# GpSimd's subtraction in a routed gated MLP made to wait for VectorE's low parts of the next step

## The chip, the cores and the metric

One core of a Trainium2 chip runs the whole program. The metric is device time in microseconds (us); the time of a kernel is the median of its runs.

## The reference

A residual block over 32 rows of 128 positions by 128 features. Each row goes through one shared gated MLP (128 to 512 and back) and through the two of eight expert MLPs that its logits choose:

```python
def _gemma_mlp(x, gate_w, up_w, down_w):
    g = jnp.einsum('bsh,hi->bsi', x, gate_w)
    u = jnp.einsum('bsh,hi->bsi', x, up_w)
    return jnp.einsum('bsi,ih->bsh', jax.nn.gelu(g, approximate=True) * u, down_w)
...
rw = jax.nn.softmax(router_logits, axis=-1)
w, sel = jax.lax.top_k(rw, 2)
w = w / w.sum(axis=-1, keepdims=True)
...
out = sum over experts of dense_w[:, e] * _gemma_mlp(x, gate[e], up[e], down[e])
out = out + _gemma_mlp(x, shared_gate, shared_up, shared_down)
return x + out
```

## The kernel before, in words

All inputs are float32. To multiply in float16 without losing much, the kernel scales each operand by a power of two and splits it in two float16 tensors: a high part (the rounded value) and a low part (the value less its high part). Each product is three matmuls: high by high, high by low, low by high.

The work is 96 steps t. Steps 0 to 31 are the shared MLP: group j = t // 4 of four rows (512 columns), block c = t % 4 of 128 of the 512 hidden features. Steps 32 to 95 are the experts: one row with one of its two experts each, with the addresses of the weights read from registers. A step runs over five engines:

- TensorE: `gate_up` of step t writes `g_ps` and `u_ps` (two buffers each); then, five steps late (LAG), `down` of step t - 5 adds into `o_ps`. Between them stand, in steps 0 to 15, matmuls that bound the norms of x and of the weights (line 499), from which the powers of two come.
- ScalarE: `gelu(t)` (line 269) from `g_ps`; then the high part of the hidden tensor of step t - 1 (`cast`, line 274); then, in steps 11 to 34, the high part of one of 24 pieces of the expert weights (line 299).
- VectorE, round t: `hidden(t)` (line 378) multiplies gelu, a factor and `u_ps` into `h32`, of which there are four buffers; in rounds 4, 8, ..., 32 the cast of step t - 1 (line 383); in rounds 0, 1, 8, 12, 16 a `mask` (line 307) and one round later `scales` (lines 315 to 322) of a norm; in rounds 2 to 8 the split of one group of x (`x_split`: high part line 327, low part line 329); in rounds 12 to 35 the low part of one piece of the expert weights (line 473); small tables of scales and routing in rounds 3, 4, 7 and 18 (lines 345 to 351, 411 to 422, 427 to 433, 355 to 364); and the additions of `o_ps` to x (lines 388 and 395).
- GpSimd: the subtraction of step t (line 247), hidden less its high part, which is the low part of the hidden tensor. It waits for the cast of its step alone. `hidden(t)` waits until the subtraction of step t - 4 is through (`lo_ok`), and so does `down` of its own step on TensorE.
- SyncE issues the loads at the start and one store per group of four rows.

The order of each engine is the program's: nothing is scheduled afterwards. TensorE can't start the first norm matmuls of step 8 (those of the `up` weights) before VectorE's mask of round 8 has freed their buffer, those of step 12 before the mask of round 12, and group j before VectorE has split it. `u_ps` of step t waits for `hidden(t - 2)`.

Of the kernel before, what the change touches and what calls it, by code (L numbers as in the profile page):

```python
# [27 lines left out]
def build(nc, xT, cond, skills, shared, outT):  # L28
    B, E = cond.shape
# [19 lines left out]
    with ctx:  # L49
# [6 lines left out]
        def sem(name):  # L56
            return ctx.enter_context(nc.semaphore(name))
# [87 lines left out]
        x_lo_ok = sem("x_lo_ok")  # L145
# [3 lines left out]
        sk_lo_ok = sem("sk_lo_ok")  # L149
# [29 lines left out]
        PIECES = {11 + n: (n // E, n % E) for n in range(3 * E)}  # L179
        X_AT = {2: 1, 3: 2, 4: 3, 5: 4, 6: 5, 7: 6, 8: 7}  # L180

        def cast_on_dve(t):
            return t < SH and t % 4 == 3
# [18 lines left out]
        def hidden_hi(t):  # L202
            return h2[:, t % NH, :, 0, :]

        def hidden_lo(t):
            return h2[:, t % NH, :, 1, :]

        def hidden_full(t):
            return h32[:, t % N32, :].rearrange("p (c s) -> p c s", c=C)
# [3 lines left out]
        @block.sync  # L213
        def _(sp):
            sp.dma_start(xT32[:, 0:GN], xT[:, 0:GN]).then_inc(x_in[0], 16)
            for q in range(3):
                sp.dma_start(wsh32[:, q * I:(q + 1) * I], shared[:, q * I:(q + 1) * I]).then_inc(sh_in[q], 16)
            sp.dma_start(xT32[:, GN:XA * GN], xT[:, GN:XA * GN]).then_inc(x_in[1], 16)
            sp.dma_start(xT32[:, XA * GN:], xT[:, XA * GN:]).then_inc(x_in[2], 16)
            for q in range(3):  # L220
                sp.dma_start(wsk32[:, q * E * I:(q + 1) * E * I], skills[:, q * E * I:(q + 1) * E * I]).then_inc(sk_in[q], 16)
            for j in range(G - 1):
                sp.wait_ge(row_added, GR * (j + 1))
                sp.dma_start(outT[:, j * GN:(j + 1) * GN], xT32[:, j * GN:(j + 1) * GN]).then_inc(stored, 16)
            for a, b in ((B - GR, B - 1), (B - 1, B)):
                sp.wait_ge(row_added, b)
                sp.dma_start(outT[:, a * S:b * S], xT32[:, a * S:b * S]).then_inc(stored, 16)
            sp.wait_ge(stored, 16 * (G + 1))

        @block.gpsimd  # L230
        def _(pool):
            nc.gpsimd.memset(zeros[:, :], 0.0).then_inc(zeros_ok, 1)
            nc.gpsimd.memset(ones32[:, :], 1.0).then_inc(consts, 1)
            nc.gpsimd.memset(ones[:, :], 1.0).then_inc(consts, 1)
            nc.gpsimd.memset(ident[:, :], 0.0).then_inc(zeroed, 1)
            pool.wait_ge(zeroed, 1)
            nc.gpsimd.affine_select(out=ident[:, :], in_=ident[:, :], compare_op=ALU.not_equal, fill=1.0, base=0,
                                    pattern=[[-1, P]], channel_multiplier=1).then_inc(consts, 1)
            for m in range(PER_WORD):
                last = nc.gpsimd.memset(digit[:, :, m], float(8 ** m))  # L240
            last.then_inc(consts, 1)
            for t in range(STEPS):
                if cast_on_dve(t):
                    pool.wait_ge(hi_dve, N_DVE[t])
                else:
                    pool.wait_ge(hi_act, N_ACT[t])
                nc.gpsimd.tensor_tensor(hidden_lo(t), hidden_full(t), hidden_hi(t), ALU.subtract).then_inc(lo_ok, 1)  # L247

        @block.scalar
# [239 lines left out]
        def _(pe):  # L489
# [106 lines left out]
            for t in range(SH):  # L596
# [33 lines left out]

            pe.wait_ge(r_words, 3)
            _, word = nc.values_load_multi_w_load_instructions(
                words[0:1, :], engines=[pe.engine], min_val=0, max_val=8 ** PER_WORD - 1,
                skip_runtime_bounds_check_because="eight numbers of 0 to E - 1, three bits each")
# [45 lines left out]
```

## Time and profile before

| | us |
|---|---|
| median of 3 runs | 233.98 |
| lowest and highest run | 232.88, 234.25 |
| the profiled execution | 232.5 |
| its span in the trace | 230.7 |
| mean granted clock of TensorE | 0.993 |

The span goes from the first to the last instruction on the engines; 1.8 us of the profiled execution lie around it. Times inside the trace count from the start of the span. A granted clock of 1.00 is 2.4 GHz, of 0.50 is 1.2 GHz. In rows of the timeline the bracket at the end gives the idle time of the engine just before the instruction and what ended it.

### The profile page before, as it was taken

To read this page: it belongs to the slowest core of one execution; us is meant where nothing else is said; L and a number is where in the kernel's file an instruction comes from. 1 tells how busy PE (TensorE), PEld (TensorE's weight loads), DVE (VectorE), ACT (ScalarE), POOL (GpSimd) and SP (SyncE) were. 2 spreads that over 40 slices of the span, in tenths; PEclk is the share of its full clock that TensorE was granted. 3 is DMA by queue.
4 is the path that set the end of the run, shared out by engine and by line. 5 is a ranking of instruction groups with operands and counts; after the bars stand their busy time and mean duration, and the time that the engine had idled before them with its cause. 6 is when DMAs were issued, how large, how long until landed. Compare 5 with 4: busy or idle time off the path is not lost.

```text
span 230.7 us, 7220 instructions
## 1 busy us (share of the span) xinstructions
PE 215.4 (93%) x2753; PEld 168.4 (73%) x2754; DVE 139.5 (60%) x256; ACT 130.8 (57%) x217; POOL 119.2 (52%) x113
## 2 busy tenths in 40 slices
PE   7784994979989999999999999999999999999995
PEld 3251542535434446899999999999999999999995
DVE  1789998649999999973444344344334434434442
ACT  5353341547777888866456556555655655555561
POOL 3024452434547778855645555555565455456543
PEclk9999799999999999999999999999999999999999
DMA  6999300000000000000010010010010010010011
GB/s 209 390 425 440 132 0 0 0 3 0 1 0 3 0 1 4 0 3 3 3 48 3 3 48 3 0 48 3 3 48 6 3 48 3 3 45 3 3 48 48
DMA packets 2671, 11.73 MB, mean 51 GB/s; under 512 B 336, under 2 KB 592, under 8 KB 2128
## 3 DMA queue, kind: packets, MB, share of 16 engines
q1 hardware_dynamic: 2592, 11.27, 12.5%
q8 instruction: 25, 0.41, 0.7%
q14 instruction: 6, 0.05, 0.1%
q10 hardware_dynamic: 48, 0.00, 0.0%
HBM read 9.18 MB, written 2.10 MB: 49 GB/s over the span
## 4 chain that ended last, share of the span: by engine, by line
PE 74%; DVE 4%; issue 1%; DVEq 0%
PE g_ps L558 9%; PE o_ps L576 6%; PE u_ps L558 6%; PE o_ps L578 6%; PE o_ps L577 6%; PE g_ps L560 6%; PE u_ps L560 6%; PE u_ps L559 6%; PE g_ps L559 6%; PE o_ps L539 2%; PE o_ps L540 2%; PE o_ps L541 2%; PE u_ps L521 1%; PE g_ps L524 1%; PE g_ps L521 1%; PE u_ps L524 1%
## 5 line engine op out<-in xcount | busy, mean ns | idle before, releaser
L247 POOL TENSOR_TENSOR h<-h 128x512 f16<-128x512 f32 x96 | 117.5, 1228 | 107.2 <-ACT h L274 87.3
L378 DVE SCALAR_TENSOR_TENSOR h<-gel,sk_factor,u_ps 128x512 f32<-128x512 f32 x64 | 47.8, 746 | 73.1 <-ACT gel L269 68.9
L269 ACT ACTIVATE gel<-g_ps,sk_gate 128x512 f32<-128x512 f32 x64 | 44.0, 687 | 56.9 <-PE g_ps L560 56.9
L274 ACT CAST h<-h 128x512 f16<-128x512 f32 x88 | 53.6, 609 | 3.9 <-DVE h L378 3.7
L558 PE MATMUL g_ps<-x,wsk 128*128 128x128 f16 x256 | 46.6, 221 | 0.4
L558 PE MATMUL u_ps<-x,wsk 128*128 128x128 f16 x256 | 46.3, 219 | 0.0
L559 PE MATMUL g_ps<-x,wsk 128*128 128x128 f16 x256 | 46.2, 219 | 0.0
L559 PE MATMUL u_ps<-x,wsk 128*128 128x128 f16 x256 | 46.2, 219 | 0.0
L560 PE MATMUL g_ps<-x,wsk 128*128 128x128 f16 x256 | 46.2, 219 | 0.0
L560 PE MATMUL u_ps<-x,wsk 128*128 128x128 f16 x256 | 46.2, 219 | 0.0
L578 PE MATMUL o_ps<-h,wsk 128*128 128x128 f16 x256 | 45.9, 219 | 0.0
L577 PE MATMUL o_ps<-h,wsk 128*128 128x128 f16 x256 | 45.9, 219 | 0.0
L576 PE MATMUL o_ps<-h,wsk 128*128 128x128 f16 x256 | 45.9, 219 | 0.0
L269 ACT ACTIVATE gel<-g_ps,sh_gate 128x512 f32<-128x512 f32 x32 | 21.9, 684 | 28.7 <-PE g_ps L527 26.7
L558 PEld LDWEIGHTS g_ps<-x,wsk 128*128 x256 | 24.9, 97 | 6.3 <-issue 3.1
L378 DVE SCALAR_TENSOR_TENSOR h<-gel,sh_factor,u_ps 128x512 f32<-128x512 f32 x32 | 23.7, 740 | 6.0 <-ACT gel L269 5.8
L473 DVE SCALAR_TENSOR_TENSOR wsk<-wsk,s_bits 128x512 f16<-128x512 f32 x24 | 25.9, 1079 | 0.1
L559 PEld LDWEIGHTS g_ps<-x,wsk 128*128 x256 | 25.1, 98 | 0.7
L558 PEld LDWEIGHTS u_ps<-x,wsk 128*128 x256 | 25.0, 98 | 0.4
L576 PEld LDWEIGHTS o_ps<-h,wsk 128*128 x256 | 24.9, 97 | 0.4
L560 PEld LDWEIGHTS g_ps<-x,wsk 128*128 x256 | 25.1, 98 | 0.0
L559 PEld LDWEIGHTS u_ps<-x,wsk 128*128 x256 | 25.1, 98 | 0.0
(97 smaller groups left out, 323.0 us busy)
## 6 DMA issues: line engine op xcount, KB each, us to landing
wsk<-skills SPq DMA_DIRECT2D x3, 2048.0 KB, 18.2
outT<-xT SPq DMA_DIRECT2D x7, 256.0 KB, 2.0
xT<-xT SPq DMA_DIRECT2D x1, 1024.0 KB, 9.3
wsh<-shared SPq DMA_DIRECT2D x3, 256.0 KB, 3.9
xT<-xT SPq DMA_DIRECT2D x1, 768.0 KB, 7.3
xT<-xT SPq DMA_DIRECT2D x1, 256.0 KB, 3.5
outT<-xT SPq DMA_DIRECT2D x1, 192.0 KB, 2.0
outT<-xT SPq DMA_DIRECT2D x1, 64.0 KB, 1.6
```

What stands on the lines that cost most here:

```text
L247: nc.gpsimd.tensor_tensor(hidden_lo(t), hidden_full(t), hidden_hi(t), ALU.subtract).then_inc(lo_ok, 1)
L269: nc.scalar.activation(gel[:, t % NG, :], g_ps[t % 2][:, :], ACT.Gelu_apprx_tanh, scale=scale).then_inc(gelu_ok, 1)
L274: nc.scalar.copy(hidden_hi(t), hidden_full(t)).then_inc(hi_act, 1)
L378: nc.vector.scalar_tensor_tensor(out=h32[:, t % N32, :], in0=gel[:, t % NG, :], scalar=factor, in1=u_ps[t % 2][:, :], op0=ALU.mult, op1=AL ...
L473: nc.vector.scalar_tensor_tensor(out=lo, in0=w, scalar=sc[:, KC + kind:KC + kind + 1], in1=hi, op0=ALU.mult, op1=ALU.subtract).then_inc(sk ...
L521: nc.tensor.matmul(out, w_hi, xh, start=True, stop=False)
L558: nc.tensor.matmul(cols, w_hi[c], xh, start=True, stop=False)
L559: nc.tensor.matmul(cols, w_hi[c], xl, start=False, stop=False)
L560: last = nc.tensor.matmul(cols, w_lo[c], xh, start=False, stop=True)
L576: nc.tensor.matmul(out, w_hi[c], hi, start=(k == 0 and c == 0), stop=False)
L577: nc.tensor.matmul(out, w_hi[c], lo, start=False, stop=False)
L578: last = nc.tensor.matmul(out, w_lo[c], hi, start=False, stop=(k == TOP_K - 1 and c == C - 1))
```

## The change

GpSimd gets more waits; no instruction is added, removed or moved on any engine. The subtraction of step t waits, besides its cast, for the low part of x that VectorE makes in round t + 1 (t = 1 to 7), or for the low part of a piece of expert weights that VectorE makes in round t + 1 (t = 11 to 34).

```diff
                 else:
                     pool.wait_ge(hi_act, N_ACT[t])
+
+                if t + 1 in X_AT:
+                    pool.wait_ge(x_lo_ok, X_AT[t + 1] + 1)
+                if t in PIECES:
+                    kind, e = PIECES[t]
+                    pool.wait_ge(sk_lo_ok, kind * E + e + 1)
                 nc.gpsimd.tensor_tensor(hidden_lo(t), hidden_full(t), hidden_hi(t), ALU.subtract).then_inc(lo_ok, 1)
```

`X_AT` maps the rounds 2 to 8 to the groups 1 to 7, and `PIECES` maps the steps 11 to 34 to the pieces 0 to 23.

GpSimd's queue before, from the last constant to the subtraction of step 11; `hi_act` and `hi_dve` are counted up by the casts on ScalarE and on VectorE:

```order
L240 MEMSET digit 1x8 x8
L247 TENSOR_TENSOR h<-h 128x4x128 [waits hi_act] x3
L247 TENSOR_TENSOR h<-h 128x4x128 [waits hi_dve]
L247 TENSOR_TENSOR h<-h 128x4x128 [waits hi_act] x3
L247 TENSOR_TENSOR h<-h 128x4x128 [waits hi_dve]
L247 TENSOR_TENSOR h<-h 128x4x128 [waits hi_act] x3
L247 TENSOR_TENSOR h<-h 128x4x128 [waits hi_dve]
```

The same stretch now; `x_lo_ok` and `sk_lo_ok` are counted up by VectorE's low parts of x and of the expert weights:

```order
L240 MEMSET digit 1x8 x8
L253 TENSOR_TENSOR h<-h 128x4x128 [waits hi_act]
L253 TENSOR_TENSOR h<-h 128x4x128 [waits x_lo_ok,hi_act] x2
L253 TENSOR_TENSOR h<-h 128x4x128 [waits x_lo_ok,hi_dve]
L253 TENSOR_TENSOR h<-h 128x4x128 [waits x_lo_ok,hi_act] x3
L253 TENSOR_TENSOR h<-h 128x4x128 [waits x_lo_ok,hi_dve]
L253 TENSOR_TENSOR h<-h 128x4x128 [waits hi_act] x3
L253 TENSOR_TENSOR h<-h 128x4x128 [waits sk_lo_ok,hi_dve]
```

The subtractions keep their order; those of steps 1 to 7 and from step 11 on (to 34) have the second wait, those of steps 0 and 8 to 10 have not.

VectorE's queue stands as it was. Its rounds 7 and 8, as they stand before (the group 6 of x, the four routing instructions, hidden of step 8, the cast of step 7, the mask, the group 7 of x); the subtraction of step 6 is now released by the second row, that of step 7 by the last:

```order
L327 TENSOR_SCALAR x<-xT,s_bits 128x4x128
L329 SCALAR_TENSOR_TENSOR x<-xT,s_bits,x 128x4x128 [waits x_hi_ok]
L427 COPY wexp<-n_ps 128x64 [waits r_routed]
L428 TENSOR_TENSOR digits<-n_ps,digit 1x64
L431 TENSOR_REDUCE words_f<-digits 1x8 [waits r_words]
L433 CAST words<-words_f 1x8 [waits r_words]
L378 SCALAR_TENSOR_TENSOR h<-gel,sh_factor,u_ps 128x512 [waits lo_ok,u_ready,gelu_ok]
L383 CAST h<-h 128x4x128 [waits h_ok]
L307 SCALAR_TENSOR_TENSOR diag<-n_ps,ident 128x128 [waits gram_ok]
L327 TENSOR_SCALAR x<-xT,s_bits 128x4x128
L329 SCALAR_TENSOR_TENSOR x<-xT,s_bits,x 128x4x128 [waits x_hi_ok]
```

Nothing stands between the low part of group 6 and the routing instructions, and nothing of these rows has moved.

## Rows read from the trace of the kernel before

**Rows 1.** Stretch, length; busy us of TensorE, weight load, VectorE, ScalarE, GpSimd; clock; DMA.
```profile
20.00:40.00 20.00, 14.98 (x89) 7.85 (x90) 19.26 (x43) 5.26 (x9) 7.29 (x6) 0.91 0.25 104
...
80.00:100.00 20.00, 20.00 (x191) 13.04 (x190) 19.96 (x27) 16.39 (x27) 15.50 (x12) 1.00 0.01 2
```

**Rows 2.** Timeline of TensorE, around its waits: start, duration, what.
```profile
21.27 0.38 PE L521 MATMUL g_ps<-x,wsh 128*128 128x512 f16 x1 [2.84 <-DVE x L327]
...
37.86 0.62 PE L499 MATMUL n_ps<-wsk 128*128 128x128 bf16 x8 [3.08 <-DVE diag L307]
...
49.22 0.62 PE L499 MATMUL n_ps<-wsk 128*128 128x128 bf16 x8 [1.54 <-DVE diag L307]
...
68.77 0.39 PE L521 MATMUL u_ps<-x,wsh 128*128 128x512 f16 x1 [0.61 <-DVE h L378]
```

**Rows 3.** Timeline of GpSimd: the subtractions of steps 2, 7 and 11.
```profile
19.09 1.15 POOL L247 TENSOR_TENSOR h<-h 128x512 f16<-128x512 f32 x1 [0.35 <-ACT h L274]
...
37.59 1.16 POOL L247 TENSOR_TENSOR h<-h 128x512 f16<-128x512 f32 x1 [2.87 <-DVE h L383]
...
48.95 1.15 POOL L247 TENSOR_TENSOR h<-h 128x512 f16<-128x512 f32 x1 [1.85 <-DVE h L383]
```

**Rows 4.** Timeline of VectorE: instructions beside a subtraction, and some of them alone.
```profile
19.18 1.09 DVE L321 TENSOR_SCALAR i_bits<-e_bits 128x4 int32<-128x4 uint32 x1
...
20.64 0.48 DVE L327 TENSOR_SCALAR x<-xT,s_bits 128x512 f16<-128x512 f32 x1
...
25.82 1.52 DVE L329 SCALAR_TENSOR_TENSOR x<-xT,s_bits,x 128x512 f16<-128x512 f32 x1
27.27 1.11 DVE L411 CAST route<-top_i 32x2 f32<-32x2 uint32 x1
...
32.19 0.72 DVE L327 TENSOR_SCALAR x<-xT,s_bits 128x512 f16<-128x512 f32 x1
...
35.04 0.75 DVE L329 SCALAR_TENSOR_TENSOR x<-xT,s_bits,x 128x512 f16<-128x512 f32 x1
...
36.32 0.16 DVE L433 CAST words<-words_f 1x8 int32<-1x8 f32 x1
...
37.09 0.42 DVE L383 CAST h<-h 128x512 f16<-128x512 f32 x1
...
37.63 1.41 DVE L327 TENSOR_SCALAR x<-xT,s_bits 128x512 f16<-128x512 f32 x1
...
48.99 1.66 DVE L473 SCALAR_TENSOR_TENSOR wsk<-wsk,s_bits 128x512 f16<-128x512 f32 x1
...
60.41 1.67 DVE L473 SCALAR_TENSOR_TENSOR wsk<-wsk,s_bits 128x512 f16<-128x512 f32 x1
...
66.19 1.20 DVE L357 TENSOR_SCALAR tmp_k<-s_bits 128x8 f32<-128x8 f32 x1
```

**Rows 5.** Timeline of VectorE: hidden of steps 21 and 25, two weight low parts between them.
```profile
70.95 0.74 DVE L378 SCALAR_TENSOR_TENSOR h<-gel,sh_factor,u_ps 128x512 f32<-128x512 f32 x1
71.61 0.99 DVE L473 SCALAR_TENSOR_TENSOR wsk<-wsk,s_bits 128x512 f16<-128x512 f32 x1
...
73.84 1.44 DVE L473 SCALAR_TENSOR_TENSOR wsk<-wsk,s_bits 128x512 f16<-128x512 f32 x1
...
78.43 0.74 DVE L378 SCALAR_TENSOR_TENSOR h<-gel,sh_factor,u_ps 128x512 f32<-128x512 f32 x1
```

**Rows 6.** Timeline of TensorE: the first matmul of steps 22 and 26.
```profile
70.07 0.38 PE L521 MATMUL g_ps<-x,wsh 128*128 128x512 f16 x1
...
77.84 0.38 PE L521 MATMUL g_ps<-x,wsh 128*128 128x512 f16 x1
```

**Rows 7.** Timeline of TensorE after its wait at 21.27: two matmuls in a row.
```profile
24.16 0.63 PE L521 MATMUL g_ps<-x,wsh 128*128 128x512 f16 x1
24.59 0.63 PE L524 MATMUL g_ps<-x,wsh 128*128 128x512 f16 x1
```

**Rows 8.** A stretch of TensorE alone: length, busy time (instructions), granted clock, DMA share, GB/s.
```profile
38.00:40.00 2.00, 2.00 (x16) 1.00 0.00 0
```

## The prediction

> **What bounds the kernel now.** I read the page's share of busy time first (TensorE 93%), then the busy time by stage, then the timeline of TensorE for each place where it waits. In the stage from 80 to 100 us TensorE is busy for 20.00 of 20 us and VectorE for 19.96 [rows 1]: two engines stand at their limit side by side. From 68.77 us on I find no further wait in its timeline, so a change to the time has to come from one of the waits before that, or from a new one. There are four that matter, all for VectorE [rows 2]: 2.84 us at 21.27 for the split of x of group 1 (step 4); 3.08 us at 37.86 for the mask of round 8; 1.54 us at 49.22 for the mask of round 12; 0.61 us at 68.77 for a hidden tensor (that of step 19, which frees `u_ps` for step 21). The third is not VectorE's backlog: it idled before that round, and the wait is the way from TensorE through gelu, hidden and mask and back. The other three come from a VectorE that is late.
>
> **What an overlap costs now.** The subtraction of step 7 runs from 37.59 to 38.75, and the high part of x beside it lasts 1.41 us in place of 0.48 and ends at 39.04, 0.29 us after GpSimd [rows 3, 4]. The subtraction of step 11 ends at 50.10 and the low part of a weight beside it at 50.65, 0.55 us after, having lasted 1.66 us in place of 0.75, as the same operation takes on x at 35.04 [rows 3, 4]. That is a full stop until GpSimd is through, then the work itself. Small instructions are caught too: 1.09 (line 321, beside the subtraction of step 2), 1.11 (line 411) and 1.20 us (line 357), where a small one alone takes about 0.2 (line 433: 0.16) [rows 3, 4]. I price such a catch at 0.9 us, a high part of x or a low part at the difference of its rows. Hidden, with one source in PSUM, takes 0.74 us beside a subtraction as well [rows 5].
>
> **The change, round by round.** The subtraction of step t now starts some 0.08 us after the low part of round t + 1 ends (that of step 7 started at 37.59, the cast that released it ended at 37.51 [rows 3, 4]), so it ends 1.24 us after that low part. What VectorE has next is no longer the low part itself but whatever follows it. Hidden (0.66 us from start to next start, 71.61 less 70.95 [rows 5]) doesn't mind; what comes behind hidden is met about 0.6 us before the subtraction ends.
>
> Rounds 2 to 8, up to the mask that TensorE waits for at 37.86:
>
> - Round 2: the subtractions of steps 1 and 2 leave their place, and line 321 is free: -0.9. TensorE's wait at 21.27 shrinks by that.
> - Round 3: the subtraction of step 1 now runs beside hidden and into the high part of group 2. VectorE starts an instruction some 0.08 us before the one ahead of it ends, so the high part would start 0.66 - 0.08 = 0.58 us after the low part of group 1 and end 1.06 us after it (0.58 + 0.48); it now ends 1.24 + 0.29 = 1.53 after it: +0.47. The subtraction of step 2 starts as the three table instructions (lines 345 to 351, of the kind of line 357) do: +0.9.
> - Round 4: the low part of group 3 goes from 1.52 to 0.75 [rows 4]: -0.77. The routing instructions, of which line 411 was caught by the subtraction of step 4, are now caught by that of step 3: 0.
> - Rounds 6 and 7: each high part of x is caught for 0.47 instead of 0.72 - 0.48 = 0.24 [rows 4]: +0.23 twice.
> - Round 7: the last routing instruction (line 433) starts at 36.32, 0.53 us after the low part of group 6 (35.04 + 0.75), and ends 0.69 after it [rows 4]; now the subtraction of step 6 holds it until 1.26: +0.57.
> - Round 8: the high part of group 7 goes from 1.41 to 0.48, but it comes after the mask, and VectorE idles behind it: 0.
>
> Sum at the mask: -0.9 + 0.47 + 0.9 - 0.77 + 0.46 + 0.57 = +0.73 us. No row shows a cast of 1x8 or a table of lines 345 to 351 beside a subtraction. From below: neither is caught, and the mask is 0.73 - 0.9 - 0.57 = -0.74. From above: the catches cost 1.2 each and not 0.9 and 0.57, +1.7. Line 411 (32x2, a cast) and line 357 (128x8) are the nearest rows and were both caught, so I take +0.7.
>
> Rounds 9 to 15: TensorE, gelu, hidden and mask make one chain, VectorE has idle time, and the 0.7 us stays until the wait at 49.22. Low parts of weights shorten, and that is covered by the wait for gelu.
>
> Rounds 16 to 19: VectorE is late again. The low part at 60.41 goes from 1.67 to 0.75 [rows 4], -0.92; line 357 was caught by the subtraction of step 18 and is now caught by that of step 17, which the low part of round 18 releases right ahead of it: 0. So hidden of step 19 comes 0.7 - 0.92 = 0.2 us earlier. TensorE, 0.7 us late, reaches step 21 at 68.77 - 0.61 + 0.7 = 68.86 and finds it done. Its wait of 0.61 is gone, and at this place it is 68.86 - 68.77 = +0.1 us late.
>
> Rounds 20 to 35: VectorE needs 78.43 - 70.95 = 7.48 us for four rounds [rows 5], TensorE 77.84 - 70.07 = 7.77 us for four steps [rows 6]. The 7.48 hold catches of 0.99 - 0.75 twice and of 1.44 - 0.75 once: 6.31 without. Now two of four low parts are met behind hidden: they end 1.24 + 0.55 = 1.79 us after the one before instead of 0.57 + 0.75 = 1.32, +0.47 each. The cast of every fourth round (line 383) is met too; no row shows one beside a subtraction, so it costs between 0 and the 0.47 of line 327, the nearest in shape, which I take. The fourth low part has an addition of line 388 ahead of it as well and is free. 6.31 + 3 x 0.47 = 7.72 us, under TensorE's 7.77: no new wait. From 100 us on nothing differs.
>
> The Trainium skill speaks against the edit (SBUF — State Buffer, Who interferes with whom): whichever of the two issues first holds the shared ports for its whole instruction and the other blocks, by order of issue. By that rule, to start GpSimd right behind a low part makes it first against what follows, so VectorE pays each time, where before GpSimd often paid; the sum above by rows has that already, and if the payer stayed the same, the four rounds would stay at 7.48 us and the end where it is.
>
> So the span changes by about +0.1 us: 232.6 for the profiled execution of 232.5. Against the median of the runs shown, 233.98, it is 234.0 in round numbers. A measurement can tell about 1%, 2.3 us, from no change.
>
> **Rivals.**
>
> *TensorE's clock falls a second time (slower, but little).* After the idle 2.84 us at 21.27 matmuls came 0.43 us apart (24.59 - 24.16) [rows 7], twice the 7.77 / 36 = 0.216 of later steps of nine: 1.2 in place of 2.4 GHz. The mean granted clock of 20 to 40 us is 0.91 [rows 1], which makes 20 x 0.09 / 0.5 = 3.6 us at the lower level; VectorE hid it. After the 3.08 us at 37.86 it stayed at 1.00 [rows 8]. This gap grows to some 4 us: the mask is 0.7 later and TensorE's step 8, which hangs on hidden of step 6, a little earlier. A fall there would not be hidden: 3 us of matmuls at half rate, of such a stretch of 3.6, cost 1.5. 234.0 + 1.5 = 235.5 us. Against it: the wait at 21.27 gets shorter, and the runs shown (232.88 to 234.25) may hold such falls already. The Trainium skill (TensorE: Matmul & The Clock Gate, HAM oscillation) says that a long enough pause sends the array back to half rate; the trace agrees for one pause of two.
>
> *VectorE falls behind TensorE in rounds 20 to 35 (slower).* The margin is 7.77 - 7.72. It decides once a subtraction starts later than 0.08 us after its release, for the two waits, say: with 0.3 us all three catches grow by 0.22 and the free low part is caught for as much, so 7.72 + 0.88 = 8.6 us. Some 3.5 times four rounds at 0.83 are 2.9, less the 0.3 us that hidden of step 19 is early: 236.6 us. For it: no row has a subtraction with two waits. Against it: the wait for the cast has long been met by then.
>
> *The new catches don't happen (faster).* With the mask at -0.74 TensorE is early at 49.22 by as much, the low part at 60.41 gives its 0.92, and the 0.61 goes as well: -1.35, 232.6 us. Against it: lines 411 and 357.
>
> **How the numbers follow.** The forecast 0.62, the clock 0.16, VectorE behind 0.10, no catches 0.12. Slower by over 1% is VectorE behind and 0.01 for a clock fall on top of late tables: 0.11. Faster by over 1% would need all of the last case and more: 0.04. The rest, 0.85, is the same. The range goes down to the last case with 0.4 us for the spread of medians, 232.2, and up to the clock case, 235.6.
>
> **What would show it.** The mean of GpSimd's subtraction falls from 1.23 to about 1.16 us; low parts of x all at 0.75; the mean of line 473 falls from 1.08 to about 0.9; casts of line 383 rise in every fourth round from 16 or 20 on; the wait at 21.27 is about 1.9 us, that for the mask of round 8 about 4, that at 68.77 gone. Wrong, if the mask of round 8 comes earlier than 37.4, if TensorE waits for `h` between 70 and 95 us, or if the clock is at the lower level after 38 us.

## The result, and the profile after

| | before | changed |
|---|---|---|
| median, us | 233.11 | 235.06 |
| lowest to highest | 232.02 to 234.29 | 233.83 to 236.33 |
| runs | 13 | 13 |
| profiled execution, us | 232.5 | 233.88 |
| its span, us | 230.7 | 232.0 |

The ratio is 1.0075, with a 95% interval of 1.0044 to 1.0106: the change costs 1.7 us. That is clear of no change, and under the 1% that the prediction set as what a measurement tells. (By the medians it is 1.9.) The predicted time was 234.0 in a range of 232.2 to 235.6, the chance of "within 1%" 0.85.

VectorE in the changed kernel, from the timeline (line numbers are 6 higher than before; the expert weights' low part is line 479):

```profile
19.37 0.17 DVE L327 TENSOR_SCALAR i_bits<-e_bits 128x4 int32<-128x4 uint32 x1
...
21.75 1.01 DVE L333 TENSOR_SCALAR x<-xT,s_bits 128x512 f16<-128x512 f32 x1
...
23.73 1.16 DVE L354 TENSOR_SCALAR tmp_g<-tmp_g,i_bits 128x8 f32<-128x8 f32 x1
...
26.54 0.75 DVE L335 SCALAR_TENSOR_TENSOR x<-xT,s_bits,x 128x512 f16<-128x512 f32 x1
...
27.46 1.15 DVE L420 TENSOR_SCALAR w_raw<-top_v,rpair 32x2 f32<-32x2 f32 x1
...
32.10 1.00 DVE L333 TENSOR_SCALAR x<-xT,s_bits 128x512 f16<-128x512 f32 x1
...
36.79 0.79 DVE L439 CAST words<-words_f 1x8 int32<-1x8 f32 x1
...
38.50 0.27 DVE L313 SCALAR_TENSOR_TENSOR diag<-n_ps,ident 128x128 bf16<-128x128 f32 x1
38.70 0.47 DVE L333 TENSOR_SCALAR x<-xT,s_bits 128x512 f16<-128x512 f32 x1
```

These answer to [rows 4]. An instruction is called caught where it is held until the subtraction beside it ends. What was caught is free (line 327: 0.17 for 1.09; low part of group 3: 0.75 for 1.52; high part of group 7: 0.47 for 1.41), and what stands behind a low part is caught instead: the high part of group 2 (1.01), a table (1.16), a routing weight (1.15), the high part of group 5 (1.00), and the cast of one row of eight numbers (0.79 for 0.16). The mask that TensorE waits for comes at 38.50; before it came at 37.42:

```profile
37.42 0.28 DVE L307 SCALAR_TENSOR_TENSOR diag<-n_ps,ident 128x128 bf16<-128x128 f32 x1
```

TensorE's waits, from its timeline, answer to [rows 2]:

```profile
20.54 0.38 PE L527 MATMUL g_ps<-x,wsh 128*128 128x512 f16 x1 [1.92 <-DVE x L333]
...
29.75 0.48 PE L632 MATMUL n_ps<-spread,ones 32*128 32x128 f32 x2 [2.64 <-DVE spread L428]
38.91 0.62 PE L505 MATMUL n_ps<-wsk 128*128 128x128 bf16 x8 [2.57 <-DVE diag L313]
50.28 0.62 PE L505 MATMUL n_ps<-wsk 128*128 128x128 bf16 x8 [1.54 <-DVE diag L313]
101.86 0.22 PE L582 MATMUL o_ps<-h,wsk 128*128 128x128 f16 x1 [0.29 <-issue]
```

The first wait is 0.92 us shorter, the one at 68.77 is gone. The last row is a wait that before has not. It reads "issue" since the matmul itself waited for its weights; VectorE's row and the weight loads' rows of that place give the times (the cause is tried in an experiment below):

```profile
99.91 1.27 DVE L479 SCALAR_TENSOR_TENSOR wsk<-wsk,s_bits 128x512 f16<-128x512 f32 x1
```

```profile
101.83 0.10 PEld L582 LDWEIGHTS o_ps<-h,wsk 128*128 x1 [0.43 <-issue]
102.71 0.10 PEld L564 LDWEIGHTS g_ps<-x,wsk 128*128 x1 [0.19 <-issue]
```

The low part at 99.91 is the last of the 24 pieces. The `down` product of step 32, which TensorE runs in its step 37, waits for all 24 (line 648 of the kernel before), and its weight load starts 0.65 us after that low part ends at 101.18. The load had stood idle for 0.43 us; the load of the next product, at 102.71, stands idle for 0.19 more, for which the profile names no releaser. Before, the last low part was through at 99.31 (98.32 + 0.99) and TensorE came at 100.78 without a wait:

```profile
98.32 0.99 DVE L473 SCALAR_TENSOR_TENSOR wsk<-wsk,s_bits 128x512 f16<-128x512 f32 x1
```

```profile
100.78 0.22 PE L576 MATMUL o_ps<-h,wsk 128*128 128x128 f16 x1
```

To see where the time goes, I took the start of the first `u_ps` matmul of each step from the timelines of two profiles and subtracted (us, after less before):

```
step    2     4     12    20    21    24    28    32    37    38    95
after  +0.19 -0.73 +1.05 +1.06 +0.28 +0.33 +0.49 +0.63 +0.63 +1.29 +1.28
```

The 0.19 at step 2 lies ahead of the change; over the profiles of this case that offset goes from -0.30 to +0.76. From there to step 20 the mask of round 8 adds 0.87. At step 21 the wait for hidden of step 19 is gone: -0.78. Steps 22 to 32 lose 0.35 in pieces of up to 0.14, too small for a bracket in the timeline. The wait for the last low part adds 0.65. After step 38 the difference stays between 1.13 and 1.44. That is theory A: four named places, 1.3 us. Theory B is the clock: that TensorE's clock falls more often in the changed kernel. The profile can't decide on it: its mean granted clock is 0.993, as in the profile of before, while 11 of the 13 runs of the changed kernel had 0.985.

### The profile page after: what moved, and what is told of

Same layout as the page of the kernel before. It is cut to its first block, busy times and chain, and to the rows that moved or that the text cites. A ratio compares the mean times of both kernels' runs of the same rounds, so it can differ in the third digit from the quotient of the medians.

```text
span 232.0 us, 7251 instructions
## 1 busy us (share of the span) xinstructions
PE 216.3 (93%) x2753; PEld 168.2 (73%) x2754; DVE 137.8 (59%) x256; ACT 130.8 (56%) x217; POOL 112.7 (49%) x113
## 4 chain that ended last, share of the span: by engine, by line
PE 77%; issue 0%; DVE 0%
PE g_ps L564 9%; PE o_ps L582 6%; PE u_ps L564 6%; PE o_ps L583 6%; PE u_ps L565 6%; PE g_ps L566 6%; PE o_ps L584 6%; PE u_ps L566 6%; PE g_ps L565 6%; PE o_ps L545 2%; PE o_ps L546 2%; PE o_ps L547 2%; PE u_ps L527 2%; PE u_ps L530 2%; PE g_ps L527 2%; PE g_ps L530 2%
## 5 line engine op out<-in xcount | busy, mean ns | idle before, releaser
L253 POOL TENSOR_TENSOR h<-h 128x512 f16<-128x512 f32 x96 | 111.0, 1158 | 115.0 <-ACT h L280 70.7
L564 PEld LDWEIGHTS u_ps<-x,wsk 128*128 x256 | 25.0, 98 | 0.5
L565 PEld LDWEIGHTS u_ps<-x,wsk 128*128 x256 | 25.1, 98 | 0.0
L566 PEld LDWEIGHTS u_ps<-x,wsk 128*128 x256 | 25.0, 98 | 0.0
```

Source lines behind the costliest of these rows:

```text
L564: nc.tensor.matmul(cols, w_hi[c], xh, start=True, stop=False)
L565: nc.tensor.matmul(cols, w_hi[c], xl, start=False, stop=False)
L566: last = nc.tensor.matmul(cols, w_lo[c], xh, start=False, stop=True)
```

## The experiments

**One half of the change each, and the clock held.** GpSimd's waits of one kind alone:

```diff
-                if t in PIECES:
-                    kind, e = PIECES[t]
-                    pool.wait_ge(sk_lo_ok, kind * E + e + 1)
```

> Only the waits for the low parts of x; GpSimd's waits for the low parts of the weights are left out. Theory A (the 1.3 us between the two profiles are four named places: mask of round 8 +1.06 at TensorE's step 12, the 0.8 us wait for hidden of step 19 gone, rounds 20 to 35 +0.36, the wait for the last low part of the weights +0.64): mask of round 8 at about 38.4 us, the wait for hidden of step 19 is there again (0.6 to 0.8 us), no wait near 101 us, time +1.0 us over before. Theory B (the difference is TensorE's clock, which falls more often since its pauses moved): the clock column tells; time +1.0 to +1.9, and the mean granted clock of the profile is 0.985 with a stretch at half rate after 38 us.

```diff
-                if t + 1 in X_AT:
-                    pool.wait_ge(x_lo_ok, X_AT[t + 1] + 1)
```

> Only the waits for the low parts of the weights. Theory A: mask of round 8 at 37.4 as before, the wait at 68.77 gone (-0.8), then +0.36 in rounds 20 to 35 and +0.64 at the last low part near 100 us: +0.2 us over before in all, mean of the low parts of the weights about 0.89 us as in the changed kernel. Theory B: as often at the lower clock as before, so no change, 0.0.

For the clock, matmuls of zeros into `g_ps[1]`, whose gelu is through, fill part of three of TensorE's pauses:

```diff
             for t in range(SH):
+                if t == C:
+                    pe.wait_ge(gelu_ok, t)
+                    keep_warm(6)
                 gate_up_shared(t)
+                if t in (ROUTE_AT, K_STEPS[1]):
+                    pe.wait_ge(gelu_ok, t)
+                    keep_warm(6 if t == ROUTE_AT else 12)
```

> The kernel before, with matmuls of zeros (nobody reads them) in TensorE's pauses of steps 4, 6 and 8. Theory A: the time of before hardly moves, within 0.3 us. Theory B: the clock stays at 1.00 after 20 us, the mean granted clock reads 1.000, and the time is that of the faster half of the runs of before, some 0.8 to 1 us under its median.

> The changed kernel with the same matmuls of zeros. Theory A: 1.3 us over the kernel before with these matmuls. Theory B: the clock at 1.00 takes the whole difference away, both within 0.4 us.

Medians of 12 runs each, against 233.23 of the kernel before (35 runs): waits for x alone 233.42 (ratio 1.0029, 1.0002 to 1.0056), waits for the weights alone 233.51 (1.0037, 1.0009 to 1.0064), before with zeros 232.42 (0.9967, 0.9937 to 0.9996), changed with zeros 233.69 (1.0027, 1.0003 to 1.0052). By step, less the kernel before:

```
step          2     4     12    20    21    28    32    37    38    95
x alone      +0.16 -0.76 +1.04 +1.04 +1.04 +1.04 +1.04 +1.04 +1.05 +0.80
weights alone-0.02 +0.27 -0.26 -0.25 -1.03 -0.82 -0.33 -0.33 +0.25 +0.44
```

The places fall apart as theory A has them. With x alone only the mask costs (+0.88 from step 2 to 12; 0.2 of it comes back between steps 38 and 44, which nothing here explains), and the wait for hidden of step 19 is as long as before:

```profile
69.81 0.39 PE L524 MATMUL u_ps<-x,wsh 128*128 128x512 f16 x1 [0.61 <-DVE h L381]
```

With the weights alone that wait goes (-0.78), steps 22 to 32 lose 0.70 (a single wait of 0.31 for hidden among them), and the last low part costs 0.58. At the end +0.80 and +0.44 make 1.24, near the 1.28 of both. For the weights alone I had expected +0.2; the pieces of rounds 20 to 35 were larger there. For x alone I had expected +1.0, and the runs give 0.2 by the medians and 0.7 by the ratio. The -0.26 at step 12 of the weights alone shows how far two profiles differ where the program is the same: GpSimd's waits are the same up to there, but another routing instruction is caught (0.94 us in place of 1.11).

With zeros the granted clock reads 1.000 in all but 2 of the 24 runs, and the changed kernel is still 233.69 - 232.42 = 1.27 us slower: theory B is not the whole. But without zeros the difference is 1.9, and the two kernels gain unequally from them: 233.23 - 232.42 = 0.8 before, 235.06 - 233.69 = 1.4 changed. So about 1.3 us of the result are the places and some 0.6 the clock (by medians of runs measured apart; the ratio 1.0075 leaves 0.4). Theory A's forecast that before would hardly move with zeros (0.3 us) was wrong, theory B's of 0.8 to 1 us right. By step the profile of before with zeros is within 0.1 us of that without at step 12: what the zeros gain lies in the executions with a lower mean clock. Sorted by that clock the runs say the same as the zeros: at 0.985 the changed kernel has a median of 235.17 (11 runs) and before, measured apart, 233.94 (10 of the 35), at 0.993 233.99 (2 runs) and 232.62 (20 runs): 1.2 and 1.4 us at an equal clock.

**The last low part, the second wait, and a way around the masks.**

```diff
-                if t in PIECES:
+                if t in PIECES and t <= 26:
```

> The changed kernel with the waits for the low parts of the weights of steps 27 to 34 left out. Theory A (places): nothing differs up to round 27 (+0.5 us over before there at most); rounds 28 to 35 take 7.5 us for four again instead of 7.9, VectorE is through with its last low part some 0.9 us earlier, and the wait of 0.65 us for it at TensorE's step 37 is gone: 0.7 to 0.8 us less than the changed kernel, +0.5 over before by place. Rival: the step of 0.65 us is TensorE's own (the reload of weights where the experts' second product begins) and stays, gain 0.1 to 0.2.

```diff
-                if cast_on_dve(t):
+                if cast_on_dve(t) and t in PIECES:
+                    pass
+                elif cast_on_dve(t):
                     pool.wait_ge(hi_dve, N_DVE[t])
```

> The changed kernel, but the subtractions of steps 11, 15, 19, 23, 27 and 31 wait for the low part of the weights alone (their cast stands ahead of it on VectorE). In the changed kernel a subtraction starts 0.14 us after the low part that releases it, before 0.08 us after its cast. If the second wait costs the 0.06 us, these six start 0.08 us after their low part and all others 0.14; if it is the sort of release (a low part and not a cast), these six start 0.14 us after as well. Four rounds of VectorE take 7.87 in place of 7.93 us in the first case; time within 0.3 us of the changed kernel.

```diff
             for t in range(STEPS):
+                if t >= K_STEPS[1] and t in MASK_AT:
+                    mask(MASK_AT[t])
                 hidden(t)
...
-                if t in MASK_AT:
+                if t < K_STEPS[1] and t in MASK_AT:
                     mask(MASK_AT[t])
```

> The kernel before with the masks of rounds 8, 12 and 16 ahead of hidden of their round, no new waits on GpSimd. TensorE's wait of 1.54 us at 49.22 is the way through gelu and hidden to the mask, so it goes; that of 3.08 at 37.86 falls by hidden and the cast, 1.0 us. Theory A: -2.6 us, the wait for hidden of step 19 stays. Rival: VectorE's backlog after 50 us takes it back, the wait for hidden of step 19 grows to 2 us or more and the time falls by under 1 us.

The fourth is this edit with GpSimd's waits for the low parts of the weights of steps 11 to 18 alone and six matmuls of zeros in each of the three pauses:

> Early masks, GpSimd's waits for the low parts of the weights of steps 11 to 18 alone, and the matmuls of zeros in TensorE's pauses. Theory A: 3.3 us under before at the clock of 1.00 (early masks 2.6, the wait for hidden of step 19 0.7), so 229.1 against 232.4 of the kernel before with such matmuls. Rival as in the run with early masks alone: under 1.5 us.

*Without the last eight waits:* 234.72 us, 10 runs, ratio 1.0046 (1.0012 to 1.0079). In its profile the wait at step 38 is 0.40 us, not gone. VectorE's last low part there and TensorE's load behind it:

```profile
102.81 0.99 DVE L479 SCALAR_TENSOR_TENSOR wsk<-wsk,s_bits 128x512 f16<-128x512 f32 x1
```

```profile
104.45 0.10 PEld L582 LDWEIGHTS o_ps<-h,wsk 128*128 x1 [0.25 <-issue]
```

Again 0.65 us from the end of the low part (103.80) to the load. I had the gain of VectorE in rounds 28 to 35 at 0.9 us; in the rows it is 0.3, since the cast of round 28 (1.00 us) was still caught, and round 35 ends the stretch in the costly half of the old pattern. So the wait moves with VectorE, and with x alone, where VectorE is through by 100.35 (99.35 + 1.00), there is none: the rival (a wait of TensorE's own) falls.

```profile
99.35 1.00 DVE L476 SCALAR_TENSOR_TENSOR wsk<-wsk,s_bits 128x512 f16<-128x512 f32 x1
```

Its profile, of an execution of 236.53 us at a mean clock of 0.978, also caught what the profiles shown so far had missed: TensorE's clock after the mask of round 8.

```profile
38.00:40.00 2.00, 0.96 (x9) 0.51 0.00 0
40.00:42.00 2.00, 2.00 (x7) 0.50 0.00 0
42.00:44.00 2.00, 2.00 (x8) 0.50 0.00 0
44.00:60.00 16.00, 14.46 (x101) 0.97 0.00 1
```

```profile
39.04 1.01 PE L505 MATMUL n_ps<-wsk 128*128 128x128 bf16 x8 [4.23 <-DVE diag L313]
```

Columns of the first: stretch, length, busy time of TensorE, granted clock, DMA share, GB/s. After a pause of 4.23 us the clock is at 1.2 GHz from 39 to beyond 44 us, and the shift against before is +3.98 at step 12. Of that 0.31 stood at step 2 and 0.87 are the mask's: 2.8 us for this fall. In the profile of the next kernel the same place (a pause of 4.24 us) shows 0.50 from 40 to 42 us and costs less: +2.90 at step 12, of which 0.75 stood at step 2, so 1.3.

The clock row of the profile's page (40 equal slices of the span, in tenths of full speed) shows how many falls an execution had. It is given here for before, changed, changed with early masks (an experiment below) and this run:

```profile
PEclk9999799999999999999999999999999999999999
PEclk9999979999999999999999999999999999999999
PEclk9998898899999999999999999999999999999999
PEclk9997997699999999999999999999999999999999
```

The six profiles with a mean clock of 0.992 or 0.993 have one fall, the three with 0.985 or 0.978 (these last two and the next kernel) have two. So, as far as these profiles go, the mean clock of a run tells whether it had a second fall: 11 of the 13 runs of the changed kernel are at 0.985, and 14 of the 35 of before at 0.985 or 0.978.

*One wait less for six subtractions:* a single run, 235.52 us, which alone can't tell whether the time stays within 0.3 us. The subtractions of steps 15 and 20 and the low parts that release them:

```profile
64.13 1.16 POOL L255 TENSOR_TENSOR h<-h 128x512 f16<-128x512 f32 x1 [1.77 <-DVE wsk L481]
...
75.49 1.17 POOL L255 TENSOR_TENSOR h<-h 128x512 f16<-128x512 f32 x1 [0.69 <-DVE wsk L481]
```

```profile
63.31 0.74 DVE L481 SCALAR_TENSOR_TENSOR wsk<-wsk,s_bits 128x512 f16<-128x512 f32 x1
...
74.14 1.21 DVE L481 SCALAR_TENSOR_TENSOR wsk<-wsk,s_bits 128x512 f16<-128x512 f32 x1
```

Step 15 has one wait and starts at 64.13, 0.08 us after 63.31 + 0.74. Step 20 has two and starts at 75.49, 0.14 us after 74.14 + 1.21. All six start so, and the 16 with two waits between 50 and 100 us start 0.14 to 0.15 us after their low part. The second wait costs 0.06 us, though the cast that it asks for has long been through. Four rounds of GpSimd take 7.86 us in place of 7.93, where 7.87 was expected.

*Early masks:* 229.17 us, 6 runs, ratio 0.9841 (0.9799 to 0.9884), 4.1 us faster. TensorE has no wait at 49 us any more, and that of round 8 is shorter:

```profile
36.72 0.62 PE L501 MATMUL n_ps<-wsk 128*128 128x128 bf16 x8 [2.04 <-DVE diag L307]
```

By step against before: -1.14 at 12, -2.85 at 16, -3.37 from 21 on. I had expected -2.6, with the wait for hidden of step 19 left as it was; 0.5 of its 0.78 us at step 21 went as well. The rows of round 16 name the cause, early masks first, before second:

```profile
57.36 0.75 DVE L475 SCALAR_TENSOR_TENSOR wsk<-wsk,s_bits 128x512 f16<-128x512 f32 x1
57.53 2.71 POOL L247 TENSOR_TENSOR h<-h 128x512 f16<-128x512 f32 x2 [1.91 <-DVE h L383]
```

```profile
60.37 2.73 POOL L247 TENSOR_TENSOR h<-h 128x512 f16<-128x512 f32 x2 [1.92 <-DVE h L383]
60.41 1.67 DVE L473 SCALAR_TENSOR_TENSOR wsk<-wsk,s_bits 128x512 f16<-128x512 f32 x1
```

Before, the mask stands between the cast that releases the subtraction and the low part, and the subtraction starts first (60.37): the low part takes 1.67 us. With the mask gone from there the low part starts first (57.36) and takes 0.75. It saves 0.92; the low part of round 17, caught for 0.37 now (1.12), takes some back. Five of its six runs have a clock of 0.992, which fits a shorter pause.

*Early masks, few waits, zeros:* 229.01 us, 6 runs, ratio 0.9824 (0.9785 to 0.9863). 229.1 was expected. It beats both kernels; against early masks alone the 0.2 us are within the spread.

**What the meetings cost in all, and the change on top of early masks.** For the first, GpSimd subtracts 2 of 128 positions of each block and the low parts of the hidden tensor stay zero elsewhere:

```diff
+            for n in range(NH):
+                nc.gpsimd.memset(h2[:, n, :, 1, :], 0.0).then_inc(zeroed, 1)
+            pool.wait_ge(zeroed, 1 + NH)
...
-                nc.gpsimd.tensor_tensor(hidden_lo(t), hidden_full(t), hidden_hi(t), ALU.subtract).then_inc(lo_ok, 1)
+                nc.gpsimd.tensor_tensor(hidden_lo(t)[:, :, 0:2], hidden_full(t)[:, :, 0:2], hidden_hi(t)[:, :, 0:2], ALU.subtract).then_inc(lo_ok, 1)
```

> The kernel before with GpSimd's subtraction cut to 2 of 128 positions of each block (the low parts of the hidden tensor are otherwise left at zero, so that part of the product is left out). What meetings of GpSimd and VectorE cost the kernel before in all. Theory A: the mask of round 8 is 3 us earlier (line 321, the low part of group 3, line 411, two high parts of x: 0.9 + 0.8 + 0.9 + 0.5), TensorE's wait there falls from 3.1 to some 1.5 since it then waits on the way through hidden and cast, the wait of 0.6 for hidden of step 19 goes: 2 to 2.5 us under before, and no arrangement of the same instructions on the two engines can bring more. Rival (the meetings are hidden under TensorE, and only the clock and the order matter): within 0.5 us of before.

> The changed kernel with the masks of rounds 8, 12 and 16 ahead of hidden. Theory A: the change costs by the same places here (mask of round 8 +0.9, rounds 20 to 35 +0.4, last low part +0.6, less what is left of the wait for hidden of step 19, 0.25): +1.5 to 2 us over the run with early masks alone, 230.7 to 231.2. Rival: with the masks out of the way the change gains, 229.2 or less.

*Small subtraction:* 228.88 us, 6 runs, ratio 0.9808 (0.9773 to 0.9842), against 233.59 of before on the same chip. Low parts of weights take 0.746 us and high parts of x 0.480, all of them:

```profile
L250 POOL TENSOR_TENSOR h<-h 128x8 f16<-128x8 f32 x96 | 21.6, 225 | 195.4 <-ACT h L277 171.6 <-DVE h L386 23.8
L476 DVE SCALAR_TENSOR_TENSOR wsk<-wsk,s_bits 128x512 f16<-128x512 f32 x24 | 17.9, 746 | 0.1
L330 DVE TENSOR_SCALAR x<-xT,s_bits 128x512 f16<-128x512 f32 x8 | 3.8, 480 | 0.0
```

By step it is -2.92 at 12 and -3.70 from 21 on, the mask and the wait for hidden; -0.21 of it stood at step 2. I had 2 to 2.5: the wait at the mask did fall to 1.71 us, but TensorE also comes to it some 1.3 us earlier. No engine waits for a subtraction in the profile of before, so the shorter one can act only through the meetings. They cost the kernel before 3.5 us by its profile, and the rival (they are hidden) falls.

*The change with early masks:* 231.07 us, 11 runs, ratio to before 0.9923 (0.9891 to 0.9956): 1.9 us over early masks alone (measured on another chip; the two ratios to before differ by as much), as theory A had it (1.5 to 2). At equal clock the same: five runs at 0.993 have a median of 230.94, five at 0.992 of early masks alone 229.08. The rival (the change gains here) falls. Its profile, at 0.985, has a second fall of the clock too, behind a pause of 3.24 us at the mask: from step 9 to step 10 it loses 1.15 us against before.

## Why the prediction was right, and where not

**The mask of round 8** was put at +0.73 us; it is 38.50 - 37.42 = 1.08, less the 0.19 that stood before the change: 0.89. Each term came as worked out: line 327 free, high part of group 2 caught (1.01 - 0.48 = 0.53 for 0.47), a table caught (1.16), the routing caught in another instruction, the high parts of groups 5 and 6 caught (1.00 and 1.01 for 0.72, so 0.28 and 0.29 for 0.23 each), the one-row cast caught (0.79 - 0.16 = 0.63 for 0.57). The open question of the sum, whether tables and a cast of eight numbers are caught at all, is answered: they are. The high parts and the cast are a little dearer, by the 0.06 us of the second wait.

**The wait at 68.77** went as forecast, -0.78 of it by step 21.

**Rounds 20 to 35** is the term that was mis-sized. The prediction had 7.72 us for four rounds against TensorE's 7.77 and so "no new wait". GpSimd's rows give the four rounds:

```profile
71.86 1.16 POOL L253 TENSOR_TENSOR h<-h 128x512 f16<-128x512 f32 x1 [1.09 <-DVE wsk L479]
...
79.79 1.16 POOL L253 TENSOR_TENSOR h<-h 128x512 f16<-128x512 f32 x1 [1.09 <-DVE wsk L479]
```

79.79 - 71.86 = 7.93 us, and TensorE lost 0.35 us. Two low parts are caught at 1.27 us (0.53 over 0.74, where 0.47 was taken), and the cast, of which no row had shown a catch, at 1.01 (0.59 over 0.42, where 0.47 was taken): 0.24 in all for the 0.21 missed.

```profile
93.83 1.01 DVE L389 CAST h<-h 128x512 f16<-128x512 f32 x1
```

This was the second rival, in its mechanism (two waits, a later start) and its point of decision, but with 0.14 us as the start it cost little.

**From 100 us on nothing differs** was wrong. The prediction looked at the waits of TensorE for hidden and forgot the one for all 24 low parts at step 37. It was met with some 0.8 us to spare (100.78 less 99.31 less the 0.65 from low part to load), so it does not show in the trace of before. Now VectorE is 1.87 us later there (101.18 less 99.31) and TensorE 0.64: 1.23 less the 0.8 leaves the 0.43 that the load waits. With the 0.19 of the load behind it 0.65 us came out; the cause of that 0.19 is open.

**The sum** of +0.1 us is therefore +1.3 by place: 0.87 - 0.78 + 0.35 + 0.65 and the 0.19 ahead of it.

**The signs** came but for two: the mean of the subtraction is 1.158 us, of the low parts of x 0.751, of line 479 0.918, the casts are caught from round 20 on, the wait at 21.27 is 1.92 and that at 68.77 gone. Two missed. The steps lose 0.35 us to hidden between 70 and 95 us, which the prediction named as a sign of being wrong. And the wait for the mask of round 8 is 2.57 us and not about 4: 2.64 us of pause stand at 29.75 in this profile, and where they don't, in the two profiles of the experiments, it is 4.23 and 4.24.

**The clock** was the first rival, as an addition with a chance of 0.16 and a price of 1.5 us. It came on top: 11 of 13 runs of the changed kernel read 0.985 and 2 read 0.993, where of 35 runs of before 21 read 0.992 or 0.993. A second fall, behind the mask, cost 2.8, 1.3 and 1.15 us in the three profiles above that have one; the profile of the changed kernel has its fall elsewhere, from 31 to 34 us (0.50), after the pause of 2.64 us, where VectorE is the one that is late and it costs nothing. That these falls make the remaining 0.4 to 0.6 us is worked out from the runs with zeros and the clocks of the runs, not read in a trace. The Trainium skill (TensorE: Matmul & The Clock Gate, HAM oscillation) has the pause as the cause; the trace agrees where the pause was 4.2 us (a fall in both profiles) and shows none after 3.08 us in the kernel before. The length of the pause alone does not decide: behind the wait for group 1, 1.92 us in the changed kernel, the clock stays at 1.00 from 20 to 26 us; with early masks as well the same wait is 1.91 us, and the clock is at 0.50 from 22 to 25 us.

So the forecast "within 1%" held, and its +0.1 us was short: by place it is 1.3, in the runs 1.7 (ratio) to 1.9 (medians). That the time of 234.0 came within 1.1 of 235.06 is in part luck: it stood on the 233.98 of three runs, where 13 have a median of 233.11, and the same sum on that median would have said 233.2.

## What to carry to other kernels

A wait that keeps two engines apart in one instruction can move the meeting to whatever stands behind it; count the instructions that follow the release, small ones first, because a cast of eight numbers was held as long (0.63 us) as one of 512 columns (0.59). Before an engine with a margin of under 1% gets slower, look up every wait on it, also those that are met in time and so appear in no list of waits. Here the larger gain lay in TensorE's waits for the masks: the mask ahead of hidden in three rounds, one moved line, brought 4.1 us.

## What was not expected of the hardware

A second wait on GpSimd, met long before, delays its start by 0.06 us (0.14 in place of 0.08). TensorE's weight load followed the low part that it waited for by 0.65 us in the two profiles shown above, where waits for hidden or a mask took 0.06 to 0.16 us. It is not that these weights are addressed by registers: in the profile with the weights alone such a load, at expert step 32, follows hidden by 0.05 us (89.05 + 0.73, then 89.83):

```profile
89.05 0.73 DVE L382 SCALAR_TENSOR_TENSOR h<-gel,sh_factor,u_ps 128x512 f32<-128x512 f32 x1
```

```profile
89.83 0.10 PEld L562 LDWEIGHTS u_ps<-x,wsk 128*128 x1 [0.48 <-DVE h L382]
```

There the kernel has the wait behind the instructions that work out the eight weight addresses; at line 648 the wait stands ahead of them. That this order makes the 0.65 us is argued from the kernel; no run moves the wait. And the kernel before is not at full clock either: six to twelve matmuls of zeros in three pauses, doing nothing, made it 0.8 us faster.
